# Moving the tally of clipped edges from the closing of the fourth layer into the linear attentions

## The chip, the cores and the metric

One core of a Trainium2 chip runs the whole kernel. The metric is the device time of one execution in microseconds (us); the kernel before has a median of 2381.57 us over three runs.

## The reference

The reference is a chain of layers over 4 images of 128 channels and 32 x 32 pixels (4 x 1024 tokens of 128 numbers): a dense attention, a local attention, a linear attention with a mixture of eight small networks, a global and local attention with a feed-forward part, and last a graph attention that chooses experts. Two parts of it are touched:

```python
# linear attention (per image b, head h)
k = _inst_norm(k); v = _inst_norm(v)
dots = jnp.einsum('bhnd,bhne->bhde', k, v)
out = jnp.einsum('bhnd,bhde->bhne', q, dots) * (1.0 / n)
...
# graph attention, M = B * N tokens of its own shape (32768), 524288 edges
e = leaky_relu(a_src[src] + a_dst[dst], negative_slope=0.2)
ee = jnp.exp(e - e_max[dst])
denom = jax.ops.segment_sum(ee, dst, num_segments=M)
```

The graph has indices up to 32768, while the kernel has 4096 tokens. An index beyond the last token is clipped to it, as the reference's array indexing does, so very many edges have the last token as their source. The kernel doesn't gather those. It only counts, for each of the 4096 destinations, how many such edges it has; that count is the tally.

## The kernel before, in words

The program is a row of stages with a barrier between them. Within a stage each of the engines has a program of its own, written out by hand; they meet at semaphores. PE is TensorE, DVE VectorE, ACT ScalarE, POOL GpSimd, SP the engine that issues most DMAs. An engine executes its instructions in program order, so an instruction that waits holds up all that stand behind it.

Where several pieces of work run beside each other, each is a Python generator that yields turn numbers (`yield 110 + 13 * t`), and `Beside` (L143) merges the generators by turn. A turn is not a time, it only sets the order of instructions on an engine.

`first_layers` splits the edges; the edges with the clipped source go into `k.last_dram`, 128 partitions x 1024 columns of codes. Next is `linear_attentions` (L1429 to L1650): four images, image b starting at turn 190 b and ending at 190 b + 520. For each image DVE takes statistics of the tokens (`norm`, L1582 to L1591), ACT normalises (L1531), PE turns the tokens (L1466), multiplies by the keys' and values' weights (L1479), ACT squares and copies (L1551, L1552), DVE sums the squares (L1605) and scales (L1620), PE makes the dots (L1488) and three further products, and the result is added to the tokens and normalised again. Then `mixture_weights` and `batch_normed_mixtures` (L1699), in which DVE, beside PE's products, works through lists of edges; `FirstLists` (L3003) is the first of them. It also loads the columns (L3018), turns each code into a destination, splits it into two digits of six bits (L3034 to L3040) and stores them as `digits_dram`.

`fourth_layer_stream` (L1902) runs the last attention over four images; each image's `tail` (scaling, output product, two layers, two normalisations, a feed-forward part, a third normalisation, features) lies beside the next image's attention. The last image's tail has no attention beside it: this is the closing. There the tally lies. DVE builds one-hot rows of both digits (`one_hots`, L2537) for 128 columns at a time, 64 instructions a round and eight rounds, and PE multiplies low by high digits, one column's two halves at a time (`multiply`, L2090), into one PSUM bank: 64 x 64 counts in each half. `TALLY_TURNS` sets the turns at which the rounds stand. Two copies, one product (L2114) and a copy (L2567) lay the counts out by token as `k.count`, which the graph attention's stage reads.

The lines that the steps below touch: L1582/L1586 (statistics and aggregation), L1488 (dots), L2090 and L2537 (tally), L2143, L2124, L2133 (products of the tail), L2422 to L2433 and POOL's L2599 (its normalisations), L3018 and L3034 to L3040 (columns and digits).

Of the kernel before, what the change touches and what calls it, by code (L numbers as in the profile page):

```python
# [1405 lines left out]
class Linear:  # L1406
# [3 lines left out]
    TURNED = (80, 500)  # L1410

    def __init__(self, nc, c):
        def sb(name, shape):
# [7 lines left out]
            ("dots", 2 * P), ("mo", 2 * P), ("g", P), ("bias", P)))  # L1421
        turns = sorted((b * self.STAGGER + at, w, b) for w, at in enumerate(self.TURNED) for b in range(B))
        self.turned_use = {(w, b): i for i, (_, w, b) in enumerate(turns)}

    def start(self, program):
        return Beside(*((b * self.STAGGER, program(b)) for b in range(B)))


def linear_attentions(nc, k, w):  # L1429

    with ExitStack() as c:
# [6 lines left out]
                 "mo_off", "g_ready", "g_off", "biased", "bias_ready", "bias_off", "chained"]  # L1438
# [3 lines left out]
         chained) = c.enter_context(stage(nc, *names))  # L1442
# [9 lines left out]
        def four(x, b, u):  # L1452
            return x[:, b, 4 * u:4 * u + 4].rearrange("p t n -> p (t n)")

        @block.tensor
        def _(pe):
# [12 lines left out]
            def program(b):  # L1469
# [10 lines left out]
                for q in range(4):  # L1480
# [32 lines left out]
            f.start(program).finish()  # L1513
# [58 lines left out]
        def _(dve):  # L1572
# [21 lines left out]
            def program(b):  # L1594
# [30 lines left out]
                for i in range(2):  # L1625
                    nc.vector.tensor_tensor(chunk(f.dots, i, P), dot_ps[:, i, 0:P], k.block32[:], ALU.mult).then_inc(masked.sem, 1)
# [10 lines left out]
            f.start(program).finish()  # L1637
# [185 lines left out]
class Fourth:  # L1823
# [17 lines left out]
    TALLY, TALLIES = 128, 8  # L1841
    TALLY_TURNS = (0, 13, 25, 35, 48, 56, 72, 83, 93, 104)

    def __init__(self, nc, k, c):
# [5 lines left out]
        with ExitStack() as last:  # L1850
            self.hot = last.enter_context(sbuf(nc, "f_hot", [P, 2, 2, 2, 64, self.TALLY // 2], BF16))
# [12 lines left out]
        self.digits = self.xn[:, 1].rearrange("p t n -> p (t n)").bitcast(BF16).rearrange("p (d n) -> p d n", d=2)  # L1864
        self.total = self.qk[:, 0, 0:256].rearrange("p (o n q) -> p o n q", o=2, q=2)
        self.place = self.qk[:, 0, 256:320]
# [1908 lines left out]
```

## Time and profile before

| | us |
|---|---|
| median of 3 runs (2380.66 to 2387.83) | 2381.57 |
| the profiled execution | 2380.62 |
| its span, first to last instruction | 2378.0 |
| PE busy in the span | 1904.3 (80%) |
| DVE busy | 1575.2 (66%) |
| ACT busy | 1041.1 (44%) |
| POOL busy | 705.8 (30%) |

The profile is of one execution. Busy times are sums of the instructions' durations with overlaps counted once; a product's end on PE is modelled, and products overlap, so PE can be busy without being at its peak. The granted clock is the share of TensorE's full speed; it has two levels, 2.4 GHz (1.0) and 1.2 GHz (0.5), and a value between them is a mean over a stretch. In a table of stretches a stretch is named by its start and end in us from the span's start. In a list in order of time, `x32` is 32 instructions merged, and what stands in brackets is how long the engine sat idle before and what released it.

### The profile page before, as it was taken

How to read it: one execution, taken by the hardware profiler on the slowest of the kernel's cores; microseconds unless marked ns; L12 is line 12 of the kernel's file. 1: busy time of each engine (PE TensorE's matmuls, PEld its weight loads, DVE VectorE, ACT ScalarE, POOL GpSimd, SP SyncE). 2: the span in 40 equal slices, each digit the busy share in tenths (PEclk: the TensorE clock that was granted, in tenths of full speed). 3: DMA queues.
4: the chain of work that ended last, by engine and by line, in shares of the span. 5: the costliest groups of instructions: out<-in, count | busy, mean ns of one | idle time of the engine just before them, and what ended most of it. 6: DMA issues, size and time to landing. Idle time of an engine off the chain costs nothing. (4 is left out here: it accounts for less than half of the span.)

```text
span 2378.0 us, 27128 instructions
## 1 busy us (share of the span) xinstructions
PE 1904.3 (80%) x9143; PEld 901.3 (38%) x9143; DVE 1575.2 (66%) x3665; ACT 1041.1 (44%) x1735; POOL 705.8 (30%) x679
## 2 busy tenths in 40 slices
PE   4986886798599766779986888887888986997994
PEld 3323422332242233546653222322332222785663
DVE  5687777778786875554745576566566664563887
ACT  1433241233304215535541766666755765123664
POOL 5203600630171041014442212313224124025760
PEclk7988998889799877879996999989997998756997
DMA  5003000300130001021002101101100100003210
GB/s 158 0 22 87 26 2 26 79 26 21 34 71 1 21 8 27 1 89 37 1 17 80 43 19 40 43 16 34 52 17 27 29 3 8 11 1 112 10 9 36
DMA packets 54677, 79.88 MB, mean 34 GB/s; under 512 B 16865, under 2 KB 27735, under 8 KB 54304
## 3 DMA queue, kind: packets, MB, share of 16 engines
q1 hardware_dynamic: 46898, 69.84, 9.7%
q10 hardware_dynamic: 4334, 7.29, 1.5%
q0 software_dynamic: 3328, 1.28, 1.1%
q8 instruction: 62, 1.02, 0.2%
q14 instruction: 55, 0.45, 0.1%
HBM read 49.84 MB, written 24.68 MB: 31 GB/s over the span
## 5 line engine op out<-in xcount | busy, mean ns | idle before, releaser
L2519 DVE TENSOR_REDUCE f_half_max<-f_ring 128x1 f32<-128x512 f32 x512 | 334.1, 684 | 272.9 <-PE f_ring L2182 272.1
L2402 ACT ACTIVATE f_probs<-f_ST 128x512 f32<-128x512 f32 x512 | 292.8, 597 | 209.3 <-PE f_ST L2209 205.2
L2182 PE MATMUL f_ring<-f_stacks 96*128 96x512 bf16 x512 | 207.3, 405 | 52.1 <-DVE f_half_max L2519 24.9
L822 DVE TENSOR_REDUCE att_half_max<-att_ring 128x1 f32<-128x512 f32 x256 | 162.5, 684 | 85.2 <-PE att_ring L704 83.8
L2209 PE MATMUL f_ST<-f_stacks 99*128 99x512 bf16 x512 | 203.3, 402 | 11.7 <-ACT f_probs L2402 11.7
L805 ACT ACTIVATE att_probs<-att_ST 128x1024 f32<-128x1024 f32 x128 | 129.3, 1023 | 154.4 <-PE att_ST L729 154.2
L2226 PE MATMUL f_O<-f_probs,f_v_ext 128*32 128x512 f32 x1024 | 152.9, 673 | 0.1
L2182 PEld LDWEIGHTS f_ring<-f_stacks 96*128 96x128 bf16 x512 | 50.6, 99 | 247.0 <-DVE f_half_max L2519 147.0
L747 PE MATMUL att_O<-att_probs,v_ext 128*64 128x512 f32 x512 | 134.2, 651 | 6.5 <-DVE att_den L841 6.5
L1317 DVE TENSOR_TENSOR loc_weighed<-loc_wide,l_pad 128x512 f32<-128x512 f32 x200 | 124.6, 683 | 17.6 <-PE loc_wide L1271 12.9
L729 PE MATMUL att_ST<-stacks 96*128 96x512 bf16 (+1 forms) x512 | 136.3, 394 | 0.0
L1769 ACT ACTIVATE bm_h<-bm_ps,bn 128x512 f32<-128x512 f32 x128 | 99.5, 778 | 78.2 <-PE bm_ps L1735 72.9
L1792 POOL TENSOR_TENSOR bm_h<-bm_h,bm_mix 128x512 f32<-128x512 f32 x64 | 81.8, 1299 | 159.8 <-ACT bm_h L1769 87.5
L3256 POOL DMA_INDIRECT ti_row<-features,slot_from x104 | 108.6, 1044 | 49.7 <-issue 49.4
L704 PE MATMUL att_ring<-stacks 96*128 96x512 bf16 x256 | 93.8, 419 | 36.8 <-DMA stacks<-parts_dram 17.1
L1135 POOL MEMSET loc_padded<- 104x1296 f32 x4 | 4.7, 1179 | 375.9 <-POOLq L43 375.9
L1299 POOL TENSOR_TENSOR loc_partial<-loc_partial,loc_weighed 128x512 f32<-128x512 f32 x88 | 110.0, 1271 | 12.9 <-DVE loc_weighed L1317 9.4
L1277 PE MATMUL loc_acc<-loc_weighed,turned 128*128 128x512 f32 x208 | 109.4, 610 | 0.3
L2090 PE MATMUL f_ring<-f_hot 128*64 128x64 bf16 x1024 | 90.7, 366 | 7.8 <-DVE f_hot L2537 7.8
L2090 PEld LDWEIGHTS f_ring<-f_hot 128*64 128x64 bf16 x1024 | 87.2, 276 | 22.5 <-issue 12.8
L2537 DVE TENSOR_SCALAR f_hot<-f_xn 128x256 bf16<-128x256 bf16 x512 | 72.3, 221 | 31.7 <-issue 17.2
L1101 PE MATMUL loc_ps<-loc_prod,place 128*32 128x512 f32 (+1 forms) x208 | 56.4, 706 | 31.3 <-DVE loc_prod L1155 31.3
(599 smaller groups left out, 3688.0 us busy)
## 6 DMA issues: line engine op xcount, KB each, us to landing
f_stacks<-f_parts SPq DMA_DIRECT2D x192, 64.0 KB, 2.3
parts_dram<-l_parts SPq DMA_DIRECT2D x8, 768.0 KB, 3.6
stacks<-parts_dram SPq DMA_DIRECT2D x24, 256.0 KB, 9.7
stacks<-parts_dram ACTq DMA_DIRECT2D x24, 256.0 KB, 10.5
f_parts<-f_parts SPq DMA_DIRECT2D x8, 768.0 KB, 3.6
es_raw<-L_ffn_edge_index SPq DMA_DIRECT2D x8, 512.0 KB, 5.2
bm_mix<-mix SPq DMA_DIRECT2D x8, 512.0 KB, 9.6
xn_cm<-x SPq DMA_DIRECT2D x4, 512.0 KB, 5.9
```

What stands on the lines that cost most here:

```text
L729: last = nc.tensor.matmul(ST[:, s % 2, n * BANK:(n + 1) * BANK], k.stacks[0:rows, 1, per * h + j, m * P:(m + 1) * P], k.stacks[0:rows, 0, ...
L747: last = nc.tensor.matmul(O[at:at + width, :], k.v_ext[:, m, h, :], probs[:, s % probs_ring, n * BANK:(n + 1) * BANK], start=(m == 0), sto ...
L805: nc.scalar.activation(probs[:, s % probs_ring, :], ST[:, s % 2, :], ACT.Exp).then_inc(probs_ready, 1)
L822: nc.vector.tensor_reduce(half_max[:, h % 2, t, n:n + 1], ring[:, i % RING], AX.X, ALU.max, negate=True).then_inc(reduced, 1)
L1299: nc.gpsimd.tensor_tensor(partial[:, n], partial[:, n], weighed[:, i % RING], ALU.add).then_inc(added, 1)
L1317: nc.vector.tensor_tensor(o_, a, v, ALU.mult).then_inc(weighed_ready, 1)
L2090: last = nc.tensor.matmul(bank[64 * a:64 * a + 64, 0:64], low, high, start=(start and m == ms[0]), stop=(stop and m == ms[-1]), tile_posit ...
L2182: nc.tensor.matmul(ring[:, i % RING], f.stacks[0:STACK, 0, at, t * P:(t + 1) * P], f.stacks[0:STACK, 1, at, n * BANK:(n + 1) * BANK], star ...
L2209: nc.tensor.matmul(ST[:, i % HALVES], f.stacks[0:STACK + 3, 1, h % HEADS, m * P:(m + 1) * P], f.stacks[0:STACK + 3, 0, h % HEADS, n * BANK ...
L2226: last = nc.tensor.matmul(O[at:at + 32, :], f.v_ext[:, h // HEADS % 2, m, h % HEADS, :], f.probs[:, s % PROBS, n * BANK:(n + 1) * BANK], s ...
L2402: nc.scalar.activation(f.probs[:, s % PROBS, n * BANK:(n + 1) * BANK], ST[:, i % HALVES], ACT.Exp).then_inc(probs_ready, 1)
L2519: nc.vector.tensor_reduce(f.half_max[:, h % 2, t, n:n + 1], ring[:, i % RING], AX.X, ALU.max, negate=True).then_inc(reduced, 1)
```

## The change

The tally leaves the fourth layer and becomes one more generator beside the four images of the linear attentions, on PE and on DVE. SP loads the columns at that stage's start. DVE makes the digits there, at turns 12 to 18, in SBUF; they are no longer made among the lists nor stored to DRAM and loaded again. A round has 96 columns in place of 128, so there are ten rounds of 96 and one of 64, with 64 one-hot instructions each. DVE fills round s over turns 60 + 85 s to 60 + 85 (s + 1), PE multiplies it over the 85 turns after that. The number and shape of PE's products stay. The counts take the dots' second bank, so the second dots product moves to the end of the first one. In the fourth layer the tally's programs, buffers, semaphores and the load of the digits go.

```diff
 class Linear:
+    TALLY, TALLY_FROM, TALLY_TURNS = 96, 60, 85
...
+    def tally_turn(self, s, share=0.0):
+        return self.TALLY_FROM + round(self.TALLY_TURNS * (s + share))
...
+    def start(self, program, *others):
+        return Beside(*((b * self.STAGGER, program(b)) for b in range(B)), *((0, other) for other in others))
 def linear_attentions(nc, k, w):
+        def dots(i):
+            return dot_ps[:, 0, 3 * i * P:(3 * i + 1) * P]
+
+        counts, spread = dot_ps[:, 1, 0:64], dot_ps[:, 1, 64:64 + MT]
...
-                            last = nc.tensor.matmul(dot_ps[:, i, 0:P], kv[:, t, (2 + i) * P:(3 + i) * P],
-                                                    kv[:, t, i * P:(i + 1) * P], start=(t == 0), stop=(t == NT - 1))
+                            last = nc.tensor.matmul(dots(i), kv[:, t, (2 + i) * P:(3 + i) * P],
+                                                    kv[:, t, i * P:(i + 1) * P], start=(t == 0 and i == 0),
+                                                    stop=(t == NT - 1 and i == 1))
...
         @block.tensor
...
+            def tally():
+                per = 4
+                for s, (lo, hi) in enumerate(f.rounds):
+                    half = (hi - lo) // 2
+                    for g in range(0, half, per):
+                        yield f.tally_turn(s + 1, g / half)
+                        if g == 0:
+                            pe.wait_ge(hot_ready, 64 * (s + 1))
+                        for m in range(g, g + per):
+                            for a in range(2):
+                                low, high = (f.hot[:, s % 2, d, a, :, m] for d in range(2))
+                                last = nc.tensor.matmul(counts[64 * a:64 * a + 64], low, high, start=(lo + m == 0),
+                                                        stop=(hi == f.rounds[-1][1] and m == half - 1),
+                                                        tile_position=(0, 64 * a))
+                    last.then_inc(hot_read, 1)
+                yield f.tally_turn(len(f.rounds) + 1) + 4
+                pe.wait_ge(counted, 2)
...
         @block.vector
...
+            def tally():
+                link = linker(dve, tally_made)
+                yield 12
+                for half in range(2):
+                    r = slice(64 * half, 64 * half + 64)
+                    nc.vector.tensor_copy(f.place[r, :], k.ident[r, r])
+                nc.vector.memset(f.total[:], 0.0)
+                dve.wait_ge(columns_in, 16)
+                link(nc.vector.tensor_scalar(f.low, f.columns, 1.0 / M, -1.0, ALU.mult, ALU.add))
+                yield 14
+                link(nc.vector.tensor_scalar(f.high, f.low, 6, None, ALU.logical_shift_right))
+                yield 16
+                link(nc.vector.tensor_scalar(f.low, f.low, 63, None, ALU.bitwise_and))
+                yield 18
+                link(nc.vector.tensor_copy(f.digits[:], f.whole))
+                per = 4
+                for s, (lo, hi) in enumerate(f.rounds):
+                    half = (hi - lo) // 2
+                    here = f.digits[:, :, lo:hi].rearrange("p d (a m) -> p d a m", a=2)
+                    for g in range(0, 64, per):
+                        yield f.tally_turn(s, g / 64)
+                        if g == 0 and s >= 2:
+                            dve.wait_ge(hot_read, s - 1)
+                        for v in range(g, g + per):
+                            nc.vector.tensor_scalar(f.hot[:, s % 2, :, :, v, 0:half], here, float(v), None,
+                                                    ALU.is_equal).then_inc(hot_ready, 1)
...
         def _(sp):
+            sp.dma_start(f.columns, k.last_dram).then_inc(columns_in, 16)
...
 def fourth_layer_stream(nc, k, f, c):
-        def tally():
...
-        def digits():
-            yield 0
-            normed.wait(sp, 1, 2 * NT)
-            sp.dma_start(f.digits, k.digits_dram).then_inc(digits_in, 16)
...
 class FirstLists:
-        sp.dma_start(self.columns[:], self.k.last_dram).then_inc(loaded, 16)
...
-        link(nc.vector.tensor_scalar(low, self.columns[:], 1.0 / M, -1.0, ALU.mult, ALU.add))
...
-        nc.vector.tensor_copy(self.digits[:], self.whole[:]).then_inc(left, 1)
...
-        sp.dma_start(self.k.digits_dram, self.digits[:]).then_inc(stored, 16)
```

## Rows read from the trace of the kernel before

**Rows 1.** Groups by line: count, busy us, mean ns, idle before (PE, DVE, closing).

```profile
L2090 PE MATMUL f_ring<-f_hot 128*64 128x64 bf16 x1024 | 90.7, 366 | 7.8 <-DVE f_hot L2537 7.8
...
L2537 DVE TENSOR_SCALAR f_hot<-f_xn 128x256 bf16<-128x256 bf16 x512 | 72.3, 221 | 31.7 <-issue 17.2 <-PE f_ring L2090 14.5
```

**Rows 2.** Table of stretches: length, busy time and count of each engine, clock.

```profile
core 0: us, PE busy (x) PEld busy (x) DVE busy (x) ACT busy (x) POOL busy (x), PEclk, DMA share, GB/s
...
900.00:1023.00 123.00, 78.89 (x354) 55.05 (x354) 69.63 (x229) 69.85 (x158) 9.37 (x4) 0.78 0.05 13
1044.00:1224.00 180.00, 179.72 (x832) 113.21 (x831) 119.65 (x197) 99.53 (x128) 81.83 (x64) 0.99 0.15 47
2020.60:2030.20 9.60, 9.60 (x112) 9.40 (x112) 9.13 (x65) 0.00 (x0) 0.73 (x1) 0.50 0.26 64
...
2057.00:2069.00 12.00, 12.00 (x105) 9.17 (x101) 8.77 (x55) 2.57 (x4) 0.00 (x0) 0.99 0.01 2
2088.00:2116.00 28.00, 28.00 (x218) 20.78 (x219) 16.89 (x109) 8.10 (x14) 7.58 (x2) 0.50 0.00 1
2014.00:2163.00 149.00, 131.38 (x1152) 111.72 (x1152) 85.86 (x573) 24.58 (x48) 23.77 (x44) 0.64 0.02 6
```

**Rows 3.** Order of time, closing: start, us, engine, line; PE's groups.

```profile
2034.27 2.94 PE L2090 MATMUL f_ring<-f_hot 128*64 128x64 bf16 x32
...
2034.38 0.69 ACT L163 ACTIVATE f_both<-f_side,f_o_bias 128x512 f32<-128x512 f32 x1 [19.92 <-PE f_side L2143]
...
2037.14 2.07 PE L2143 MATMUL f_side<-f_o,turned 128*128 128x512 f32 x2
...
2042.05 3.40 PE L2124 MATMUL f_side<-f_both,turned 128*128 128x512 f32 x4
...
2057.42 1.98 PE L2124 MATMUL f_side<-f_both,turned 128*128 128x512 f32 x4
...
2120.40 0.69 DVE L2499 TENSOR_TENSOR f_xn<-f_side,f_xn 128x512 f32<-128x512 f32 x1 [5.14 <-PE f_side L2133]
...
2122.48 2.05 PE L2133 MATMUL f_side<-turned,f_hid 128*128 128x128 f32 x16
```

**Rows 4.** Order of time, closing: DVE's normalisations and one-hots.

```profile
2076.11 0.69 DVE L2499 TENSOR_TENSOR f_xn<-f_side,f_xn 128x512 f32<-128x512 f32 x1 [0.80 <-PE f_side L2133]
...
2082.39 0.26 POOL L2599 TENSOR_TENSOR f_norm_tail<-f_norm_tail 128x8 f32<-128x8 f32 x1 [50.18 <-DVE f_norm_tail L2433]
...
2109.11 3.88 DVE L2537 TENSOR_SCALAR f_hot<-f_xn 128x256 bf16<-128x256 bf16 x28
...
2124.57 0.69 DVE L2499 TENSOR_TENSOR f_xn<-f_side,f_xn 128x512 f32<-128x512 f32 x1 [1.84 <-PE f_side L2133]
...
2133.42 0.26 POOL L2599 TENSOR_TENSOR f_norm_tail<-f_norm_tail 128x8 f32<-128x8 f32 x1 [36.21 <-DVE f_norm_tail L2433]
...
2145.66 1.65 DVE L2422 BATCH_NORM_STATS2 f_moments_tail<-t_tm 128x6 f32<-128x128 f32 x8 [7.11 <-POOL t_tm L2661]
...
2148.77 0.21 POOL L2599 TENSOR_TENSOR f_norm_tail<-f_norm_tail 128x8 f32<-128x8 f32 x1 [3.14 <-DVE f_norm_tail L2433]
```

**Rows 5.** Order of time, start of the linear attentions, DVE.

```profile
900.60 1.65 DVE L1582 BATCH_NORM_STATS2 l_stats<-t_tm 128x6 f32<-128x128 f32 x8 [0.32 <-PEq L43]
...
902.28 0.64 DVE L1586 BATCH_NORM_AGGREGATE l_s<-l_stats 128x2 f32<-128x6 f32 x8
```

**Rows 6.** By tile: digits' instructions (ns min/median/max) and the columns' landing.

```profile
L3034 DVE TENSOR_SCALAR fl_whole<-fl_columns x1: 1757/1757/1757, 1065.7 to 1065.7; 128x1024 int32<-128x1024 f32 x1
...
L3040 DVE CAST fl_digits<-fl_whole x1: 1227/1227/1227, 1069.9 to 1069.9; 128x2048 bf16<-128x2048 int32 x1
...
DMA to landing us min/median/max: 3.5/3.5/3.5
```

More of the change, by code:

```diff
@@ L1511, in program @@
                 yield from transposes(1, b)
-            f.start(program).finish()
+            def tally():
[15 more added lines that the diff above has]
+                pe.wait_ge(counted, 2)
+                for odd in range(2):
+                    last = nc.tensor.matmul(spread, f.total[:, odd].rearrange("p n o -> p (n o)"),
+                                            f.place[:, MT * odd:MT * (odd + 1)], start=(odd == 0), stop=(odd == 1))
+                last.then_inc(spread_out, 1)
+            f.start(program, tally()).finish()
         @block.scalar
@@ L1635, in program @@
                 nc.vector.tensor_copy(chunk(k.xn_cm[:, b], 1), bank).then_inc(turned[1].off, 1)
-            f.start(program).finish()
+            def tally():
[24 more added lines that the diff above has]
+                                                    ALU.is_equal).then_inc(hot_ready, 1)
+                yield f.tally_turn(len(f.rounds) + 1) + 2
+                dve.wait_ge(hot_read, len(f.rounds))
+                for odd in range(2):
+                    nc.vector.tensor_copy(f.total[:, odd, :, odd], counts).then_inc(counted, 1)
+                yield f.tally_turn(len(f.rounds) + 1) + 6
+                dve.wait_ge(spread_out, 1)
+                nc.vector.tensor_copy(k.count[:], spread).then_inc(tallied, 1)
+            f.start(program, tally()).finish()
         @block.sync
         def _(sp):
+            sp.dma_start(f.columns, k.last_dram).then_inc(columns_in, 16)
             for out, name in ((k.m1[:], "W1"), (k.m2[:], "W2"), (k.mo[:], "Wo")):
@@ L1991, in fourth_layer_stream, with starts @@
     LAYER = [(0, 0), (1, 0), (0, 1), (1, 1)]
-    def tally_turn(s, share):
-        lo, hi = (f.TALLY_TURNS[min(i, f.TALLIES + 1)] for i in (s, s + 1))
-        return lo + (hi - lo) * share
-    def starts(pre, local, tail, first=None, tally=None, others=()):
+    def starts(pre, local, tail, first=None, others=()):
         programs = [(0, pre(0))] + ([] if first is None else [(0, first())])
@@ L2084, in local @@
                                  stop=True).then_inc(x1.ready, 1)
-        def multiply(bank, hot, ms, start, stop):
-            for m in ms:
-                for a in range(2):
-                    low, high = (hot[:, d, a, :, m] for d in range(2))
-                    last = nc.tensor.matmul(bank[64 * a:64 * a + 64, 0:64], low, high, start=(start and m == ms[0]),
-                                            stop=(stop and m == ms[-1]), tile_position=(0, 64 * a))
-            return last
         def first():
@@ L2229, in mix @@
             last.then_inc(mixed_ready, 1)
-        before, beside = starts(pre, local, tail, first, tally)
+        before, beside = starts(pre, local, tail, first)
         for _ in range(10):
@@ L2572, in laps @@
             count_laps(nc, k, linker(dve, laps_counted))
-        before, beside = starts(pre, local, tail, None, tally, (laps,))
+        before, beside = starts(pre, local, tail, None, (laps,))
         before.finish()
```

97 lines of the change are left out of this document (18 added, 79 removed).

## The prediction

> **What bounds the kernel now.** I read the page first, then the table of stretches, then the order of time inside the two stages that the change touches. The kernel is a row of stages with barriers between them, so a stage is worth what its own last chain is worth. Two stages matter. The closing of the fourth layer (2014 to 2163 us) is a single chain of the last image through POOL, PE, ACT and DVE, with the tally laid between its links: PE is busy 131.4 of 149 us there, and 90.7 us of that are the tally's 1024 small products [rows 1, 2]. The linear attentions (900 to 1023 us) have no tally yet; PE is busy 78.9 of 123 us, DVE 69.6 [rows 2]. The stage between them that made the digits (1044 to 1224 us) has PE busy 179.7 of 180 us [rows 2], so its DVE work is covered.
>
> **What the closing gives back.** The tally costs there only where a link of the chain finds PE or DVE occupied. On PE I took, for each of the chain's 14 product groups that follow a tally string, the time from the end of the ACT or DVE instruction that released it to its start. The first: ACT ends at 35.07 (2034.38 + 0.69), the group starts at 37.14, 2.07 us. The last: DVE ends at 21.09, the group starts at 22.48, 1.39 us [rows 3]. All 14 give 28.1 us; an unhindered handoff takes about 0.05, so 14 x 0.05 = 0.7 remain and 27.4 go. On DVE the third normalisation has no tally beside it and goes from its first statistic to POOL in 2148.77 - 2145.66 = 3.11 us; the two before it take 2082.39 - 2076.80 = 5.59 and 2133.42 - 2125.26 = 8.16 us, because one-hots stand between their steps [rows 4]. That is 2.5 + 5.0 = 7.5. Sum: 34.9 us.
>
> This keeps PE's clock as it is now. It is 0.50 in some of these stretches and 0.99 in others [rows 2], and the same group of four passes takes 3.40 us at the one and 1.98 at the other [rows 3], a ratio of 0.58. If all groups ran slow, the five that are quicker now would lose 6.3 us, and the gain would be 28.6. If all ran fast, the others, 29.6 us together, would shrink by 42%, 12 us, and it would be 47. I take 35: the tally did not hold the clock up. A string of 112 of its products alone ran at a granted 0.50 [rows 2], so its going takes no clock away. Nothing is late next but the chain itself: DMAs, POOL's roots and ACT's normalisations are unchanged, and the stage behind starts on the last store.
>
> **What the linear attentions pay: the head.** The new DVE program puts, after image 0's statistics and ahead of its aggregation, two copies, a memset, a wait for the loaded columns and four linked instructions on 128x1024. The DMA is issued at about 900.6 and the same load landed in 3.5 us before [rows 6], so 904.1 at the earliest. The four instructions take 1.76 + 1.65 + 0.69 + 1.23 = 5.3 us, with their handoffs 5.5; the first and the last of the four are shown [rows 6]. The aggregation that starts at 902.28 [rows 5] starts at about 909.6: 7.4 us. Behind that wait on DVE stands image 0's whole normalisation, behind it ACT, and behind ACT every product of PE, so nothing hides it. In the old place the four were under a PE that never rested, so they return nothing there.
>
> **The tally on PE.** The products have the same shape and number: 1024 x 9.60 / 112 = 87.8 us [rows 1, 2]. The stage has 123 - 78.9 = 44.1 us of idle PE. How much of idle PE a tally fills when a chain in program order surrounds it, the closing shows: without tally it would last 149 - 35 = 114 us with 131.4 - 90.7 = 40.7 busy, so 73 idle, and the tally got 90.7 - 35 = 56 us into them, 76%. 76% of 44.1 are 33.5; 87.8 - 33.5 = 54.3 us stick out. Ends of this: at full clock the stage's own products shrink. With a mean clock of 0.78 [rows 2] 44% of the time was slow; 0.44 x 78.9 x 0.58 + 0.56 x 78.9 = 64.3 us. With the closing's share of idle left over (10.6) and the head that is a stage of 64.3 + 87.8 + 10.6 + 7.4 = 170, and with only the first 5 us idle 165, which is +42. At the slow clock throughout the own products need 111 us, the stage 217, +94. I take the middle, since heavy and small products alternate here as in the closing, where both clocks occur.
>
> **The tally on DVE.** 704 one-hots instead of 512, ten rounds of 192 elements and one of 128. A string of 28 with 256 elements took 3.80 us until the next instruction, 0.136 each [rows 4]. No row has 192 elements; the price lies between three quarters of that, 0.102, and all of it, so 70 to 96 us, and I take 0.12, 83 us, midway. With 69.6 and the head DVE comes to 160, under PE's stage of 186, so it adds no term. PE waits for a round's one-hots, and DVE for the round before last to be read; on PE all later products of the four images queue behind that wait. The turns put a whole round between filling and reading, so I charge nothing; if DVE is late it is in the 94.
>
> **The small moves.** SP loads the columns ahead of the three mixture loads, which are wanted 140 us later: nothing. The 512 KB column load and digit store leave the mixtures' stage: 0 to 2 us, taken as 0, since PE was full. SP's digit load and the wait ahead of it in the fourth layer, with image 3's moves behind it, go: 0 to 0.6, taken as 0. The second dots product moves to the other end of one bank: 0. The final two copies and the spread product come at the end of the linear stage: 0 to 1, taken as 0.
>
> **Sum.** 54.3 + 7.4 - 34.9 = +26.8 us. The profiled execution took 2380.62 us (its span 2378.0 and 2.6 around it), 0.95 under the median of the three runs: 2380.6 + 26.8 + 0.95 = 2408 us. The forecast's own range is 2395 to 2422.
>
> **Rivals.**
> *Slow clock.* Tally strings between the products pull the linear stage down to the low clock throughout. For it: a stretch with PE busy 28 of 28 us, tally and heavy groups mixed, at 0.50. Against it: another such at 0.99 [rows 2]. The stage is 217: 94 - 35 = +59, 2441 us. Chance 0.12.
> *Switching.* In the closing a string of 32 and the next group together cost more than their parts: 2.87 against 32 x 0.0857 = 2.74, and 2.07 for two passes against 1.70 [rows 3], so up to 0.5 a round trip. The new order has strings of 8 products and about 17 round trips in each of four images, 68 against some 20 in the closing, so 48 x 0.5 = 24 us more: 2432. I left it out of the sum because many groups of this stage already stand alone behind a wait and pay their end now. The Trainium skill, TensorEngine Tiling (Array Packing), Key Properties, says that changing the tiling mode drains the engine; by it every string would pay, which is the 2432 above; the row agrees that something is paid. Chance 0.10.
> *Full clock in the linear stage.* The stage is 165: 42 - 35 = +7, 2389 us. For it: the mixtures' stage, where PE never rests, was granted 0.99 [rows 2]. Chance 0.12.
> *Faster: full clock in both stages.* PE's own products then need 64.3 us and leave 123 - 64.3 = 58.7 idle. If the tally fills all of it, 87.8 - 58.7 = 29.1 us stick out, with the head +36.5, a stage of 159.5; and if the closing's bare chain runs at full speed too it gives 47: -10.5, 2371 us. It decides from a linear stage below 123 + 47 - 7 = 163 us together with a closing below 149 - 44 = 105. Against it: the closing left a quarter of its idle unfilled, and its bare chain has PE busy less than half of the time. Chance 0.10.
>
> **How the numbers follow.** The forecast has the remaining 0.56. About 0.3%, 7 us, is what a measurement of this kernel can tell from no change. The faster rival is the faster chance, 0.10; full clock in the linear stage alone, at the very edge of it, is the chance of the same, 0.12; the rest is slower, 0.78. The range 2382 to 2442 leaves out the faster rival and the far ends of the slow one and of the switching, which could come together.
>
> **What would show it.** The first aggregation of the linear stage about 7 us after where it stands now, counted from the stage's start; that stage about 185 us, with PE its fullest engine at some 167 busy; the closing about 114 us with PE groups starting 0.05 us behind their release; the digits' old stage unchanged at about 180 us. I would be wrong if the linear stage stays under 163, if its clock is at either end throughout, or if the closing's chain finds another engine in its way.

## The result and the profile after

The changed kernel takes 2439.35 us, median of four runs (2433.08 to 2444.43), against 2381.51 us of the kernel before measured beside it: a ratio of 1.0235, 95% interval 1.0204 to 1.0267. It is slower, as forecast, but by 58 us where 27 were forecast.

The two profiled executions differ by 53.4 us of span (2431.4 against 2378.0). I cut both at the same instructions. The linear stage goes from DVE's first statistics to its first `mw_feat`; "end" goes from the start of the last mixing products (`f_O`) to the end of the span and holds the closing and the unchanged graph attention.

| stretch, us | before | after | difference | forecast |
|---|---|---|---|---|
| ahead of the linear stage | 900.6 | 895.8 | -4.8 | 0 |
| linear stage | 123.4 | 210.2 | **+86.8** | +61.7 |
| mixtures, PE's products | 180.1 | 179.6 | -0.5 | 0 |
| mixtures' end to the first score product | 26.6 | 30.5 | +3.9 | 0 |
| fourth layer's attention | 761.1 | 764.5 | +3.4 | 0 |
| last mixing product to the end | 366.4 | 330.9 | **-35.5** | -34.9 |

The mixture weights, between the linear stage and the mixtures, took 19.8 us in both and are left out. The differences that are not in bold are taken up with the unchanged kernel's second profile, below. The closing gave back 0.6 us more than was forecast, and nearly all of the profiled miss is in the linear stage.

Table of stretches of the kernel after (length, busy time and count by engine, clock), beside [rows 2]: the linear stage, then 194 us with the mixture weights and most of the mixtures.

```profile
core 0: us, PE busy (x) PEld busy (x) DVE busy (x) ACT busy (x) POOL busy (x), PEclk, DMA share, GB/s
895.80:1106.00 210.20, 181.36 (x1382) 135.05 (x1382) 158.96 (x942) 71.07 (x158) 9.79 (x4) 0.77 0.04 11
1106.00:1300.00 194.00, 184.36 (x831) 117.37 (x832) 121.04 (x201) 100.31 (x130) 78.87 (x62) 0.94 0.12 38
```

PE is busy 181.4 us, not the 167 of the forecast, and idle 28.8, not 18. The clock, 0.77, is that of before (0.78). Groups by line in the same stretch, beside [rows 1] (instructions, busy us, mean ns, idle before):

```profile
L1548 PE MATMUL l_dots_ps<-l_hot 128*64 128x64 bf16 x1024 | 96.3, 361 | 9.1 <-DVE l_hot L1707 9.1
L1707 DVE TENSOR_SCALAR l_hot<-l_digits 128x192 bf16<-128x192 bf16 (+1 forms) x704 | 92.2, 204 | 5.9 <-PE l_dots_ps L1548 5.7
...
L1502 PE MATMUL l_kv_ps<-w_kv,l_xc 128*128 128x512 f32 x64 | 39.3, 703 | 0.3 <-ACT l_kv L1598 0.3
```

The products took 96.3 us instead of 87.8, the one-hots 92.2 instead of 83, and PE waited 9.1 us for one-hots. The stage's own key and value products grew too, from 34.2 to 39.3. Order of time on PE shows where the products' extra is (start, us, line, merged count):

```profile
914.69 0.89 PE L1548 MATMUL l_dots_ps<-l_hot 128*64 128x64 bf16 x8 [2.02 <-DVE l_hot L1707]
915.51 1.13 PE L1502 MATMUL l_kv_ps<-w_kv,l_xc 128*128 128x512 f32 x2
916.57 1.53 PE L1548 MATMUL l_dots_ps<-l_hot 128*64 128x64 bf16 x16
918.03 2.07 PE L1502 MATMUL l_kv_ps<-w_kv,l_xc 128*128 128x512 f32 x2
...
929.78 6.65 PE L1548 MATMUL l_dots_ps<-l_hot 128*64 128x64 bf16 x80
936.36 1.12 PE L1489 MATMUL l_turn<-ident,l_xn 128*128 128x128 f32 x4
```

From start to next start, 8 products take 0.82 us, 16 take 1.46, 80 take 6.58: 0.08 for each and 0.18 for each string, whatever makes up the 0.18. Most strings stand between products that were back to back before; only the string of 80 stands where PE used to wait for ACT ahead of the transposes.

The head, on DVE, beside [rows 5, 6]:

```profile
899.42 0.69 DVE L1691 TENSOR_SCALAR l_hot<-l_hot 128x1024 int32<-128x1024 f32 x1 [1.31 <-DMA l_hot<-last_columns]
900.15 0.69 DVE L1693 TENSOR_SCALAR l_hot<-l_hot 128x1024 int32<-128x1024 int32 x1
900.88 0.69 DVE L1695 TENSOR_SCALAR l_hot<-l_hot 128x1024 int32<-128x1024 int32 x1
901.60 1.23 DVE L1697 CAST l_digits<-l_hot 128x2048 bf16<-128x2048 int32 x1
902.87 0.64 DVE L1632 BATCH_NORM_AGGREGATE l_s<-l_stats 128x2 f32<-128x6 f32 x8
```

The four instructions take 3.3 us, not 5.3, and the aggregation stands 7.1 us behind the stage's start (895.81), where before had 1.7: 5.4 instead of 7.4.

The closing on PE, beside [rows 3]:

```profile
2100.41 2.21 PE L2265 MATMUL f_O<-f_probs,f_v_ext 128*32 128x512 f32 x16
2120.31 2.08 PE L2182 MATMUL f_side<-f_o,turned 128*128 128x512 f32 x2 [17.69 <-POOL f_o L2648]
...
2131.43 3.75 PE L2163 MATMUL f_side<-f_both,turned 128*128 128x512 f32 x4 [1.51 <-ACT f_straight L163]
2136.69 1.96 PE L2163 MATMUL f_side<-f_both,turned 128*128 128x512 f32 x4 [1.51 <-ACT f_straight L163]
...
2157.83 1.12 PE L2081 MATMUL f_side<-ident,f_x 128*128 128x128 f32 x4 [9.29 <-ACT f_x L2303]
...
2207.22 1.12 PE L2081 MATMUL f_side<-ident,f_x 128*128 128x128 f32 x4 [24.18 <-ACT f_x L2303]
```

It is the bare chain, at both clocks as before: groups of the same form take 3.75 us at a granted 0.50 and 1.96 at 1.00. Its three long waits, 17.7, 9.3 and 24.2 us, matter at the end of this document.

### The profile page after: what moved, and what is told of

It reads as the page before. It is cut to its first block and busy times, and to the rows that moved or that the text cites. A ratio compares the mean times of both kernels' runs of the same rounds, so it can differ in the third digit from the quotient of the medians.

```text
span 2431.4 us, 27309 instructions
## 1 busy us (share of the span) xinstructions
PE 1918.1 (79%) x9143; PEld 894.8 (37%) x9143; DVE 1587.7 (65%) x3857; ACT 1042.8 (43%) x1735; POOL 700.9 (29%) x679
## 3 DMA queue, kind: packets, MB, share of 16 engines
q8 instruction: 63, 1.03, 0.2%
## 5 line engine op out<-in xcount | busy, mean ns | idle before, releaser
L2441 ACT ACTIVATE f_probs<-f_ST 128x512 f32<-128x512 f32 x512 | 292.8, 597 | 214.1 <-PE f_ST L2248 210.1
L1317 DVE TENSOR_TENSOR loc_weighed<-loc_wide,l_pad 128x512 f32<-128x512 f32 x200 | 124.7, 684 | 17.5 <-PE loc_wide L1271 12.8
L1548 PE MATMUL l_dots_ps<-l_hot 128*64 128x64 bf16 x1024 | 96.3, 361 | 9.1 <-DVE l_hot L1707 9.1
L1707 DVE TENSOR_SCALAR l_hot<-l_digits 128x192 bf16<-128x192 bf16 (+1 forms) x704 | 92.2, 204 | 5.9 <-PE l_dots_ps L1548 5.7
L1548 PEld LDWEIGHTS l_dots_ps<-l_hot 128*64 128x64 bf16 x1024 | 79.3, 219 | 39.3 <-issue 25.7
```

What stands on the lines that cost most here:

```text
L1317: nc.vector.tensor_tensor(o_, a, v, ALU.mult).then_inc(weighed_ready, 1)
L1548: last = nc.tensor.matmul(counts[64 * a:64 * a + 64], low, high, start=(lo + m == 0), stop=(hi == f.rounds[-1][1] and m == half - 1), tile ...
L2441: nc.scalar.activation(f.probs[:, s % PROBS, n * BANK:(n + 1) * BANK], ST[:, i % HALVES], ACT.Exp).then_inc(probs_ready, 1)
```

## Experiments

All are edits of the changed kernel unless said otherwise. "Stage" is the linear stage, cut as above, from the one profile of each kernel; its numbers, PE's and DVE's busy time are in the tables. Two pairs of profiles hold the same linear stage: it took 123.4 and 122.8 us in the kernel before, 129.7 and 132.2 in the two split kernels at the end. So a difference under some 2.5 us says nothing. The time's ratio is against the kernel before in the same series. Edits are shown shortened, and a theory's line is the range that its expectation gave it.

**Which engine carries the surplus.** My theory was PE's products, with the one-hots hidden (A); rivals were the one-hots in DVE's program order (B) and the changes between strings and groups (C).

```diff
 # head only and one-hots only: products
+                        if g + per < half and lo + g > 0:
+                            continue
 # head only and products only: one-hots
+                        if s >= 2:
+                            continue
-                            pe.wait_ge(hot_ready, 64 * (s + 1))
+                            pe.wait_ge(hot_ready, 64 * min(s + 1, 2))
 # strings of 32: tally() of PE
-                per = 4
+                per = 16
```

> Left out: 928 of the 1024 tally products and 576 of the 704 one-hots (two rounds of one-hots and 8 products a round stay), so the count is not made. The digits, copies and the wait ahead of the first aggregation stay. All theories agree here: the linear stage falls from 210.2 us to 123.4 + 5.4 for the head + 0 to 10 for what is left of the tally, 129 to 139 us, and the rest of the program stays as in the changed kernel. It is the yardstick for the next two.

> Left out: 928 of the 1024 tally products (8 a round stay); all 704 one-hots stay. Theory A, as predicted, PE alone carries the tally and DVE's one-hots hide: the linear stage within 4 us of that with the head only, 129 to 143 us. Theory B, the one-hots lengthen the chain because they stand in program order between DVE's own steps: 155 us or more.

> Left out: 576 of the 704 one-hots; all 1024 products stay and read the first two rounds' one-hots. Theory A, PE carries the tally and its term was only sized too low: the linear stage stays at 200 us or more. Theory A with the term as predicted: 180 to 190. Theory B, DVE's one-hots made the surplus: 175 us or less.

> The same products, one-hots and waits; on PE a due time is given to 32 products instead of 8, so 32 strings instead of 128. Theory C, each change between a tally string and the stage's own groups costs (0.18 us at the end of a string, as much or twice as much at its beginning): 96 changes fewer take 17 to 52 us off, the linear stage is 158 to 193 us. Theories A and B: the number of strings does not matter, 204 to 216 us.

| | stage | PE busy | DVE busy | time, ratio (interval) |
|---|---|---|---|---|
| head only | 140.3 | 88.0 | 89.7 | 0.9945 (0.9926 to 0.9965) |
| one-hots only | 169.0 | 88.3 | 156.5 | 1.0063 (1.0042 to 1.0083) |
| products only | 198.9 | 180.7 | 90.8 | 1.0182 (1.0146 to 1.0218) |
| changed kernel | 210.2 | 181.4 | 159.0 | 1.0235 (1.0204 to 1.0267) |
| strings of 32 | 202.9 | 166.6 | 157.8 | 1.0229 (1.0208 to 1.0251) |

The products alone leave 18.3 us of PE idle (198.9 - 180.7), the 18 that the forecast left; what it missed there is busy time (the stage is 1.1 us short of A's line). The one-hots alone cost 28.7 us over the head, so B holds too: on top of the products they cost 11.3. Strings of 32 take 15 us of busy time away, but the stage only gets 7.3 shorter, 10 us short of C's line and 1.1 off that of A and B. Each theory had a part of it. The head only missed its own line by 1.3 us; it still held the first 128 one-hots, and the next run takes them out.

**The head, the waits between rounds, and how much idle time the tally fills.**

```diff
 # digits only: no one-hots, 8 products of the digits themselves
-                        for v in range(g, g + per):
-                            nc.vector.tensor_scalar(...)
+                        pass
 # head late: turns of the copies, the wait and the digits
-                yield 12 / 14 / 16 / 18
+                yield 51 / 52 / 53 / 54
 # no handoff
-                            pe.wait_ge(hot_ready, 64 * (s + 1))
+                            pe.wait_ge(hot_ready, 64)
-     low, high = (f.hot[:, s % 2, d, a, :, m] ...)
+     low, high = (f.hot[:, 0, d, a, :, m] ...)
-                        if g == 0 and s >= 2:
-                            dve.wait_ge(hot_read, s - 1)
-     f.hot[:, s % 2, :, :, v, 0:half]
+     f.hot[:, min(s, 1), :, :, v, 0:half]
 # four rounds
-    TALLY, TALLY_FROM, TALLY_TURNS = 96, 60, 85
+    TALLY, TALLY_FROM, TALLY_TURNS = 96, 60, 200
-        self.rounds = [...]
+        self.rounds = [...][:4]
```

> Left out: all one-hots and all but 8 of the products, so no count is made; the digits at the head and the two copies and the spread product at the end stay. It splits the 16.9 us by which the linear stage of the kernel with the head only (140.3) is above that of before (123.4). Theory H, the head alone: 123.4 + 5.5 = 129 us, up to 130, and the other 11 come from the 128 one-hots that stood at the start of image 0. Theory T, the copies and the spread product at the end hold the stage: 138 us or more.

> The whole tally; on DVE the copies, the memset, the wait for the columns and the four digit instructions come behind image 0's normalisation instead of ahead of its aggregation. As predicted, nothing hides the head in its old place: the aggregation goes from 7 us behind the stage's start back to 1.7, and the stage loses the same 5.4: 205 us. Rival: the tally begins later by as much and the stage ends with it, 209 to 212 us.

> All one-hots and all products, but the products of every round read the first round's one-hots, and later rounds write the other buffer, so neither engine waits for the other at a round's end, and the count is wrong. Theory W, the surplus of both engines over the products alone (210.2 against 198.9) is the waits between rounds: 197 to 201 us. Theory D, it is the one-hots in program order between DVE's own steps: 206 us or more.

> Left out: 7 of the 11 rounds; 384 products and 256 one-hots stay, spread over the whole stage (a round every 200 turns instead of 85). The products are 384 x 0.094 = 36 us. Theory F, as predicted, idle PE is filled first (33.5 of the 44 idle us): the stage is at most 8 us above that with the digits only, 137 at most. Theory G, each product costs the same share from the first on (58.6 us for 928, 0.063 each, with DVE's share 0.075): 129 + 24 to 29, 153 to 158 us.

| | stage | PE busy | DVE busy | time, ratio (interval) |
|---|---|---|---|---|
| digits only | 129.2 | 79.1 | 74.2 | 0.9842 (0.9807 to 0.9877) |
| head late | 209.9 | 182.2 | 160.3 | 1.0191 (1.0149 to 1.0232) |
| no handoff | 205.6 | 178.9 | 158.7 | 1.0201 (1.0174 to 1.0229) |
| four rounds | 156.0 | 118.9 | 104.3 | 0.9986 (0.9970 to 1.0002) |

Theory H: the head alone costs 5.8 us (129.2 - 123.4), and the first 128 one-hots with 88 products another 11. But under the whole tally the profiles show no cost of the head: made late, the aggregation is back at 1.68 us behind the stage's start and the stage is as long as in the changed kernel, within 0.3, where 5.4 less were expected. That part of the forecast fell, as far as one profile of each kernel can tell. The times don't decide it: the intervals of the ratios overlap. What holds the stage's other end then was not tried. The waits between rounds are 4.6 us (210.2 - 205.6): W fell, since 197 to 201 was its line; D said 206 or more and is missed by 0.4, which one profile can't tell from a hit. Four rounds fell on G's side: 384 products with their 256 one-hots cost 26.8 us over the digits only, 0.070 a product, close to what each of the 1024 costs in the whole tally, (210.2 - 129.2) / 1024 = 0.079. The idle PE was not filled first: of 50.1 us (129.2 - 79.1), 37.1 were still idle. How the 26.8 divide between products and one-hots these runs don't show.

**Fewer changes, and strings placed at waits.** The third series asks whether the surplus of busy time is the changes, and whether a string is free where PE waits. The unchanged kernel was profiled a second time with it.

```diff
 # products of 32 only: products only, and in PE's tally()
-                per = 4
+                per = 16
 # four in gaps: four rounds, and
-    TALLY, TALLY_FROM, TALLY_TURNS = 96, 60, 85
+    TALLY, TALLY_FROM, TALLY_TURNS = 96, 77, 190
-                        yield f.tally_turn(s + 1, g / half)
+                        yield f.tally_turn(s + 1)
```

> Left out: 576 of the 704 one-hots. All 1024 products, as in the kernel with the products only (198.9 us, PE busy 180.7), but in 32 strings of 32. Theory C, the changes between strings and the stage's own groups make the 13.7 us by which PE's busy time is over the predicted 167: busy falls to 166 to 169 and, with the 18 idle us unchanged, the linear stage to 184 to 188, the predicted 185. Rival: longer strings delay the chain's own steps by what they save, and the stage stays at 195 to 200 with 30 us idle.

> Left out: 7 of the 11 rounds, as in the kernel with four rounds spread over the stage (156.0 us). The 96 products of each round now stand in one string, just ahead of the transposes of the next image, where PE waited 4.3 to 7.2 us for ACT before the change. Theory P, what counts is whether a string stands where PE waits in program order: 4 x 8 us of strings against 4 gaps of 4 to 7, the stage is 131 to 142 us. Theory G, each product costs its share wherever it stands: 150 to 158 us.

> As the kernel before it in this list (7 of 11 rounds left out, one string of 96 ahead of each image's transposes), with the digits made behind image 0's normalisation. If the head is hidden only where the tally fills the stage, it comes off here in full: 5.4 us less than that kernel. If it is hidden in any case: 0 to 2 us less.

> The kernel before, unchanged, profiled once more, for the spread of stages that the change does not touch: from the end of the mixtures to the fourth layer's first score product 26.6 us and its attention 761 us in the first profile; the changed kernel and its variants show 26.5 to 31.1 and 762 to 777. If these are the program's, this run shows 26.6 and 761 within 2 us; if they vary from run to run, more.

| | stage | PE busy | time, ratio (interval) |
|---|---|---|---|
| products only, strings of 32 | 185.3 | 166.2 | 1.0132 (1.0097 to 1.0168) |
| four in gaps | 153.3 | 106.0 | 0.9983 (0.9962 to 1.0004) |
| the same, head late | 149.7 | 107.4 | 0.9985 (0.9963 to 1.0008) |
| before, again | 122.8 | 78.2 | 1.0001 (0.9979 to 1.0023) |

C holds for the busy time. Table of stretches, the products only with strings of 32:

```profile
898.65:1083.95 185.30, 166.20 (x1382) 136.03 (x1382) 90.52 (x366) 70.58 (x158) 9.76 (x4) 0.82 0.05 12
```

The stage is the forecast 185, with the forecast 167 busy and 18 idle. By line, the tally's products fall from 95.8 to 88.1 us, which is the 87.8 of the forecast; the keys' and values' products fall from 39.3 to 34.9. The granted clock is 0.82 here and 0.78 with strings of 8, so part of what the stage's own products gain may be the clock; the runs don't separate that.

Theory P fell at first: 153.3 is on G's side. The order of time on PE of that kernel (four in gaps) says why:

```profile
949.88 1.02 PE L1502 MATMUL l_kv_ps<-w_kv,l_xc 128*128 128x512 f32 x2
959.15 7.93 PE L1548 MATMUL l_dots_ps<-l_hot 128*64 128x64 bf16 x96 [8.25 <-DVE l_hot L1707]
967.01 1.11 PE L1489 MATMUL l_turn<-ident,l_xn 128*128 128x128 f32 x4
```

The string was at the gap, but it waited through the whole of it for the last one-hots of its round and ran afterwards; so did the other three, after 5.9 to 8.3 us. The head here costs 3.7 us, between the two lines of its expectation.

The second profile of the unchanged kernel begins its linear stage at 887.5 instead of 900.6 and has 26.6 us between mixtures and scores, and 765.7 us of attention instead of 761.1. The attention's differences are then within the spread of one program; for the 26.6 against some 30.5 this run shows none, and in the other kernels both values occur (26.6 with four in gaps, 31.1 with four rounds), whatever their linear stage. The traces show what differs. Four product groups of that stretch, one of them here from before and from after, take about half the time in the one case:

```profile
1242.12 1.10 PE L2029 MATMUL f_side<-xn_cm,turned 128*128 128x512 f32 x2 [0.87 <-ACT f_qk L163]
```

```profile
1325.45 2.04 PE L2095 MATMUL f_side<-xn_cm,turned 128*128 128x512 f32 x2 [0.87 <-ACT f_qk L163]
```

The granted clock over the four is 1.00 before and 0.51 after, and they make 3.6 of the 3.9 us. In every trace with some 26.6 us it is 1.00 there, in every other one 0.50 to 0.52. Why it is at the one level or the other stays open.

**What the one-hots cost, and the string with its inputs ready.** The fourth series takes the waits away at strings of 32, halves DVE's elements, and lets each round of one-hots in the gap kernel end 76 turns earlier.

```diff
 # one-hots of half
+                    n = half if s < 2 else half // 2
-     f.hot[:, s % 2, :, :, v, 0:half], here
+     f.hot[:, s % 2, :, :, v, 0:n], here[:, :, :, 0:n]
 # four ahead: four in gaps, and in DVE's tally()
-                        yield f.tally_turn(s, g / 64)
+                        yield f.tally_turn(s, 0.6 * g / 64)
```

> All one-hots and all products, strings of 32, no waits between the engines at a round's end (every round reads the first round's one-hots, so the count is wrong). With the waits and strings of 32 the stage took 202.9 us, and 185.3 with the products alone. Theory W, the one-hots cost only by PE's waits for a round of them (16.1 us of waits there): 185 to 190 us. Theory D, they cost in DVE's own program order, ahead of steps that PE waits for: 195 us or more.

> The changed kernel, with the one-hots from the third round on written for half of the round's columns only (96 elements instead of 192, so the count is wrong); the number of instructions, all products and all waits stay. If DVE's time carries part of the stage, half of the elements take some 0.03 us off each of 576, 17 us of DVE's busy time, and the stage comes down from 210.2 towards the 198.9 of the products only: 199 to 205 us. If it is only PE's number of strings and order: 208 to 212.

> 7 of the 11 rounds left out, one string of 96 products ahead of each image's transposes as in the 153.3 us kernel; there each string waited for the last one-hots of its round until the gap that it was meant for was over (8.25 us of wait, then 7.93 of products). Now a round's one-hots end 76 turns earlier, ahead of the two normalisations of DVE. Theory P, a tally string is free where PE waits in program order: the string starts at the gap's start and the stage is 131 to 142 us. Theory G: the one-hots delay the normalisations instead, 148 to 155 us.

| | stage | PE busy | DVE busy | time, ratio (interval) |
|---|---|---|---|---|
| strings of 32, no handoff | 198.1 | 168.8 | 157.9 | 1.0165 (1.0126 to 1.0204) |
| one-hots of half | 206.2 | 180.1 | 145.5 | 1.0175 (1.0147 to 1.0203) |
| four ahead | 136.5 | 110.2 | 103.3 | 0.9906 (0.9880 to 0.9932) |

At strings of 32 the one-hots cost 17.6 us over the products alone (202.9 - 185.3). 4.8 of them are the waits between rounds and 12.8 remain without any wait (198.1 - 185.3): D. Halving the elements took 13.5 us of DVE's busy time and 4.0 of the stage, between the two lines: DVE's time counts, but not fully.

Four ahead is the test of placement. Same products, same one-hots, same strings as four in gaps:

```profile
940.83 1.02 PE L1502 MATMUL l_kv_ps<-w_kv,l_xc 128*128 128x512 f32 x2
941.78 7.93 PE L1548 MATMUL l_dots_ps<-l_hot 128*64 128x64 bf16 x96
949.64 1.11 PE L1489 MATMUL l_turn<-ident,l_xn 128*128 128x128 f32 x4
```

The string starts when the stage's products end, and the transposes follow 8.81 us after that last group's start, where four in gaps needed 17.13. The stage is 7.3 us over the digits only, against 26.8 for the same work spread over the turns. P holds, with its condition: the inputs must be ready. Not all of the earlier start is kept: the dots behind the transposes now wait 3.48 us for DVE's scaling, as they did before the change (3.47), and the stage is 16.8 us shorter than with four in gaps.

**A kernel faster than both.** This points to a count in two places. 384 columns go to the linear stage as in four ahead, with their digits made behind image 0's normalisation; 640 stay in the closing in five rounds of 128, with strings of 128 in its three long waits and of 16 in the short ones; the digits stay with the mixtures as before. The sum of both is added into `k.count`.

```diff
 # against the kernel before, closing of the fourth layer
-    TALLY, TALLIES = 128, 8
-    TALLY_TURNS = (0, 13, 25, 35, 48, 56, 72, 83, 93, 104)
+    TALLY, TALLIES, TALLY_FROM, TALLY_END = 128, 5, Linear.COLUMNS, 104
+    HOT_TURNS = (0, 16, 27, 57, 88)
+    # turn, round, first and last group of 8 products
+    PRODUCT_TURNS = ((10, 0, 0, 16), (34, 2, 0, 2), (38, 2, 2, 4), (42, 2, 4, 6), (47, 2, 6, 8), (51, 1, 0, 16),
+                     (63, 2, 8, 10), (67, 2, 10, 12), (71, 2, 12, 14), (75, 2, 14, 16), (83, 3, 0, 16), (92, 4, 0, 16))
```

> The whole count, in two places, each string where PE waits in program order. 384 columns go to the linear attentions, as in the kernel that took 136.5 us there, with the digits of those columns made behind image 0's normalisation; the other 640 stay in the closing, whose one-hots and strings are laid into its waits of 18, 9 and 24 us and, 16 products at a time, into the waits of 1.5 us between its product groups. The digits of the 640 come from where they were made before the change. Placement theory: the linear stage at 130 to 137 us, 7 to 13 over before; the closing loses its 640 products' 55 us into 51 us of long waits, 5 to 15 us over the bare 330 from the last mixing product to the end, where before had 366; together 10 to 25 us under before, 2356 to 2371. Rival: the closing's strings still delay the chain as each did before, 35 x 5/8 = 22 us over the bare one, and the whole is within 5 us of before.

It takes 2367.06 us against 2382.49, a ratio of 0.9944 (0.9920 to 0.9968). The linear stage is 129.7 us, 6.3 over before; from the last mixing product to the end it is 338.3, 28.2 under before. The closing's rounds and strings were laid out anew as well, so how much of the gain is the split, and how much that layout, is not shown. The closing's one-hots on DVE and, in a second fence, POOL at the same time:

```profile
2036.60 8.77 DVE L2618 TENSOR_SCALAR f_hot<-f_xn 128x256 bf16<-128x256 bf16 x64
...
2087.26 13.13 DVE L2618 TENSOR_SCALAR f_hot<-f_xn 128x256 bf16<-128x256 bf16 x64 [7.13 <-PE f_ring L2169]
2100.31 0.69 DVE L2570 SCALAR_TENSOR_TENSOR f_hid<-f_bent,f_straight 128x512 f32<-128x512 f32 x1
```

```profile
2087.32 2.42 POOL L2731 TENSOR_TENSOR f_xn<-f_x,wide 128x1024 f32<-128x1024 f32 x1 [3.33 <-ACT f_x L2345]
2089.82 2.34 POOL L2733 TENSOR_TENSOR f_xn<-f_xn,wide 128x1024 f32<-128x1024 f32 x1
```

The same 64 instructions took 4.4 us longer beside two POOL instructions of 4.8 together, and the chain's next DVE step was late by it. So that round was moved:

```diff
-    HOT_TURNS = (0, 16, 27, 57, 88)
+    HOT_TURNS = ((0,), (16,), (27,), (66, 70, 74, 78), (88,))
```

> The split kernel with one thing moved: the fourth of the closing's five rounds of one-hots, 64 in one string of 13.13 us that began together with two POOL instructions of 2.42 and 2.34 us and delayed the next DVE step of the chain by 4 us, now goes in four strings of 16 behind the four DVE steps of the feed-forward part. If the 4.5 us over the other rounds' 8.6 are POOL's two instructions, the four strings take 2.1 to 2.3 us each, and the closing goes from 338.2 to 334 to 336; the whole moves by 0.1 to 0.2%, less than these rounds can tell. If the one-hots are slow for another reason, or the strings of 16 delay the chain, the closing is at 337 or more.

```profile
2092.13 2.26 DVE L2618 TENSOR_SCALAR f_hot<-f_xn 128x256 bf16<-128x256 bf16 x16
2095.11 0.69 DVE L2570 SCALAR_TENSOR_TENSOR f_hid<-f_bent,f_straight 128x512 f32<-128x512 f32 x1 [0.71 <-ACT f_straight L163]
2095.72 2.25 DVE L2618 TENSOR_SCALAR f_hot<-f_xn 128x256 bf16<-128x256 bf16 x16
```

Four strings of 2.25 us are 9.0 instead of 13.1, and the stretch to the end is 335.6 us. The kernel takes 2361.17 us against 2379.93, a ratio of 0.9922 (0.9895 to 0.9949). The two intervals overlap, and 2.7 us of the stretch are little beside the 2.5 by which the unchanged linear stages of these two kernels differ, so what the move shows is the strings' time. Both are faster than the kernel before and than the changed one.

## Why the forecast was too low

**The closing** came out at -35.5 us against -34.9, but not term by term:

```profile
2148.57 0.69 DVE L2538 TENSOR_TENSOR f_xn<-f_side,f_xn 128x512 f32<-128x512 f32 x1 [2.21 <-PE f_side L2172]
...
2152.40 0.21 POOL L2603 TENSOR_TENSOR f_norm_tail<-f_norm_tail 128x8 f32<-128x8 f32 x1 [32.14 <-DVE f_norm_tail L2472]
```

```profile
2130.60 0.68 ACT L163 ACTIVATE f_straight<-f_side,qb 128x512 f32<-128x512 f32 x1
```

The two hindered normalisations [rows 4] now take 3.14 us each, counted as in the forecast from the end of the DVE step ahead of them (2149.26) to POOL's first root step (2152.40); that is 7.5 of the 35.5, as foreseen. PE's groups now start 0.14 to 0.15 us behind their release (ACT ends at 2131.28, the group above starts at 2131.43), not 0.05. So of the 28.1 us of the 14 groups 2.0 remain and 26.1 went, where 27.4 were foreseen. The other 1.9 us are assigned to nothing, and the kernels without a tally in the closing differ by more among themselves, 328.7 to 331.1 us from the last mixing product to the end. That the total came so close is in part luck.

**The mixtures' stage** stayed at 180 us [rows 2], with the digits gone from it.

**The tally on PE** is the first failed step: "54.3 us stick out". Its two factors came apart. The idle time left over was right as a total, 18.3 us with the products only. Busy time was not: the price of 0.0857 a product came from a string of 112 [rows 2], and in strings of 8 a product costs 0.102. Busy time was 180.7 instead of 167; with strings of 32 it was 166.2 and the stage 185.3. The rival "Switching" had this mechanism, 24 us at up to 0.5 a round trip; the measured price is 14.5 us for 96 strings, 0.15 each, a part of it perhaps clock. Most of the 0.5 was a misread row: two passes take 2.08 us in the bare closing too (2120.31 above), with no tally beside them, at a granted 0.50 as then. What is left of it, 2.87 - 2.74 = 0.13, is near the 0.15. I had left the changes out of the sum because groups "already stand alone behind a wait", but most strings stood between groups that had been back to back. The Trainium skill, TensorEngine Tiling (Array Packing), Key Properties, says that changing the tiling mode drains the engine; the 0.18 us that each string adds agrees with it in kind, but no run separates such a drain from other costs at a string's ends.

**The share of idle time** was right by coincidence. I took 76% from the closing as if a tally fills idle time. Four rounds show that it doesn't by itself: 26.8 us for work that fits into the idle time, and 7.3 once its strings stood at the waits with inputs ready. What share gets filled depends on where strings and one-hots stand in program order.

**The tally on DVE** is the second failed step: "adds no term", because 160 us are less than 186, and "I charge nothing" for the waits. DVE was busy 159 us as forecast (though with 92 of one-hots instead of 83) and still cost 11.3 us over the products alone: 4.6 for waits between rounds, and 6.7 that stay without these waits, which I put down to one-hots ahead of steps that PE and ACT wait for. Comparing totals of two engines doesn't price this.

**The head** was 5.4 us instead of 7.4, since the four instructions had been priced by rows of the mixtures' stage [rows 6], where the first two ran beside POOL (last section). "So nothing hides it" fell as well: with the whole tally around it, it cost nothing that can be seen in the profiles.

The sum: 185.1 forecast, 13.7 more busy time, 11.3 for the one-hots, which makes 210.1, and 210.2 measured. How the 25 us divide depends on the order in which they are taken. From the products alone in strings of 32 (185.3), the shorter strings add 13.6 us and then the one-hots 11.3; the other way round the one-hots add 17.6 and then the shorter strings 7.3. The other part of the 31 us between forecast and median is outside the two stages and in the spread: the profiled execution was the shortest of the four, 6.3 us under their median.

**The rivals.** "Slow clock" gave 2441, close to the result, for a reason that did not occur: the clock was 0.77 after 0.78. For the same reason the rivals with a full clock failed. The faster one also needed a linear stage under 163 us; PE alone was busy 181. The whole count doesn't fit there; 384 columns cost 6 to 9 us.

## What to carry to other kernels

In this kernel work laid beside a chain was cheap only where its engine already waits in program order and the work's own inputs are ready by then; the same 384 products and 256 one-hots cost 26.8 us spread evenly by turn, 24.1 at the right waits with late inputs, and 7.3 with inputs ready. Price small products in the string length that they will have, and price a second busy engine by what stands behind its instructions, not by whether its total is below the other's. Before moving a whole piece of work, count how much of it the waits of each place hold: split over two places it was 0.6 to 0.8% faster than in the one place, and 3% faster than in the other.

## What the runs showed that I had not expected

**One of DVE's one-hots stands still beside a large POOL instruction.** In the linear stage eight one-hots took 3.20 us, with POOL's addition of 128x1024 running from 937.71 for 2.47 us; eight others took 1.03:

```profile
937.71 2.47 POOL L1731 TENSOR_TENSOR t_tm<-t_tm,l_bias 128x1024 f32<-128x1024 f32 x1 [27.41 <-ACT l_xn L1577]
937.88 3.20 DVE L1707 TENSOR_SCALAR l_hot<-l_digits 128x192 bf16<-128x192 bf16 x8
...
941.60 1.03 DVE L1707 TENSOR_SCALAR l_hot<-l_digits 128x192 bf16<-128x192 bf16 x8
```

Of the eight, the first took 2.37 us and ended 0.07 after POOL's addition; the other seven took 0.20 each. The split kernel showed the same: two of the 64 one-hots in the 13.13 us took 2.41 and 2.37, each ending 0.08 after one of POOL's two instructions, and moving the round away from them gave 9.0. In the changed kernel's linear stage only two of the 704 were hit, 2.37 and 1.04 us, so this is a small part of what the one-hots cost there. The Trainium skill, SBUF — State Buffer, Who interferes with whom, names a port pair that DVE and GpSimd share as an exclusive lock; the rows agree.

**The same instruction had two prices.** The digits' first two steps took 0.69 us each in the linear stage and had been 1.76 and 1.65 among the mixtures' lists [rows 6]. The trace of before has POOL at two additions just then:

```profile
1065.61 2.95 POOL L1792 TENSOR_TENSOR bm_h<-bm_h,bm_mix 128x512 f32<-128x512 f32 x2 [4.00 <-ACT bm_h L1769]
```

The two steps started at 1065.67 and 1067.46, beside them; the third started at 1069.15, after them, and took 0.69 there too. In the linear stage POOL stood idle during them. So the forecast's price of the head very likely held POOL's time, as with the one-hots; no run moved these additions away.
